# Row normalisation moved from VectorE to ScalarE, and the first tile and the closing additions reordered

### What is the reference?

```python
x = x + _L0_xattn_ref(_layernorm(x), ctx, ctx, w_q, w_kv, w_concat)   # 16 heads of 16, keys = ctx twice
x = x + _L0_ffn_ref(_layernorm(x), router_w, gate_w, up_w, down_w)    # top 2 of 8, hidden 1024
x = x + _L1_xattn_ref(_layernorm(x), ctx, ctx, Wq, bq, Wk, bk, Wv, bv)  # one head of 256
x = x + _L1_ffn_ref(_layernorm(x), gate_w, w1, w2, w3, w1s, w2s, w3s)   # top 2 of 8, hidden 256, plus a shared expert

def _layernorm(x, axis=-1, eps=1e-05):
    return (x - mean(x)) / sqrt(var(x) + eps)

# experts of layer 0: e over 8, w_tok the token's renormalised weight, mean_w its mean over the expert's tokens
h = silu(xf @ gw.T) * (xf @ uw.T)
out = out + mask[:, None] * (h @ dw.T) * mean_w
# layer 1: rows scaled by their score, silu(xe @ w1[e]) * (xe @ w3[e]) @ w2[e], added to the shared expert's output
```

### What does the change do?

It has five parts.

- In the loop of the layer-0 attention VectorE normalised the rows of five groups. For four of them (groups 2 and 3 of the input, groups 0 and 1 of the rows after attention) it is now ScalarE's, as scale * x + bias in four activations, two at `st` 8 and two at `st` 10; GpSimd forms the bias, -mean * scale, in two small operations after the root. Groups 0 and 1 of the rows after attention were normalised at `st` 5.
- The scaling of the layer-1 query weights on VectorE goes from block 38 to block 41. Group 2's rows after attention stay on VectorE, in two halves with another split between them.
- For the first expert tile, VectorE splits the weight blocks 1 to 3 ahead of the gathered rows instead of behind them.
- ScalarE scales and copies the first tile's output behind the rounding of the next tile's weight blocks 4 and 5, instead of ahead of it.
- At the end each of the eight loads of routed rows has a semaphore of its own and is added once it has landed; for groups 2 and 3 the shared expert's part is added last; and the last group is stored in two halves, each once it is complete.

```diff
@@ -162,6 +162,7 @@
         mv1 = {k: sb(f"mv1_{k}", [P, NG, GT, 2]) for k in "ab"}
         rs1 = {k: sb(f"rs1_{k}", [P, NG, GT]) for k in "ab"}
         nm1 = sb("nm1", [P, NG, GT])
+        nm_r = sb("nm_r", [P, NG, GT])
 
 
         mx = sb("mx", [P, NT])
@@ -295,6 +296,10 @@
 
             return ((6, 7), (2, 5))[g][h]
 
+        def y_sem(g, c):
+
+            return (yl_in[g], 32) if c else ((x_first, 32), (x_half, 32), (w_in0, 32), (ws_in, 64))[g]
+
         def landed_late(g, c):
 
             if g < 2:
@@ -571,7 +576,7 @@
 
             def load_y(y_d, g, landing):
                 for c in range(TOP):
-                    sp.dma_start(landing(g, c), rows(y_d, c * NG + g)).then_inc(yl_in[g], 16)
+                    sp.dma_start(landing(g, c), rows(y_d, c * NG + g)).then_inc(y_sem(g, c)[0], 16)
 
             def load_sums(g):
                 sp.dma_start(x_all[:, g * GT:(g + 1) * GT, :], rows(x1_d, g)).then_inc(yl_in[g], 16)
@@ -618,11 +623,14 @@
                 sp.wait_ge(y1_st[t % RING], ring_sum(t, RING))
             for g in range(NG):
                 load_y(y1_d, g, landed_late)
-            for g in range(NG):
+            for g in range(NG - 1):
                 sp.wait_ge(x5_ok, g + 1)
                 sp.dma_start(rows(out_d, g), group(x_all, g)).then_inc(so_st, 16)
-
-            for s, v in ((so_st, 32 * NG), (xn_st, 64 * NG)):
+            for h in range(2):
+                sp.wait_ge(x5_ok, NG + h)
+                sp.dma_start(rows(out_d, NG - 1)[:, 2 * h:2 * h + 2, :], group(x_all, NG - 1)[:, 2 * h:2 * h + 2, :]).then_inc(so_st, 16)
+
+            for s, v in ((so_st, 32 * NG + 16), (xn_st, 64 * NG)):
                 sp.wait_ge(s, v)
 
 
@@ -643,6 +651,12 @@
                 rs = n["rs"][:, k % 2, :]
                 link(g.tensor_scalar(rs, n["mv"][:, :, 1], EPS, None, ALU.add))
                 g.tensor_tensor(rs, rs, mhalf[:, :], ALU.pow).then_inc(n["rstd"], 1)
+
+            def shift_rows(i, n, k):
+
+                pool.wait_ge(n["rstd"], k + 1)
+                link(g.tensor_tensor(nm_r[:, i, :], n["mv"][:, :, 0], n["rs"][:, k % 2, :], ALU.mult))
+                g.tensor_scalar(nm_r[:, i, :], nm_r[:, i, :], -1.0, None, ALU.mult).then_inc(nm0_ok, 1)
 
             link(g.memset(ones[:, :], 1.0))
             g.affine_select(out=ident[:, :], in_=ones[:, :], compare_op=ALU.is_equal, fill=0.0, base=0,
@@ -712,8 +726,11 @@
                     outputs_lo(gr - 1, 1)
                 if st == 6 and gr + 2 < NG:
                     root(na, gr + 2)
+                    shift_rows(gr, na, gr + 2)
                 if st == 2 and gr >= 2:
                     root(nb, gr - 2)
+                    if gr < NG:
+                        shift_rows(gr, nb, gr - 2)
                 if b < NBLK:
                     w = width(UNIT[b], b - FIRST[UNIT[b]])
                     pool.wait_ge(p_ex, b + 1)
@@ -959,6 +976,21 @@
                 act.wait_ge(kv_raw, b + 2)
                 copy(v_hi[:, b, :, :], vraw[:, b, :, :]).then_inc(kv_hi, 1)
 
+            def rows_normed(g, part):
+
+                n, k = (na, g + 2) if g < 2 else (nb, g - 2)
+                if part == 0:
+                    act.wait_ge(nm0_ok, g + 1)
+                    if g < 2:
+                        act.wait_ge(na["mm"], KC * (g + 2))
+                    elif g == 3:
+                        act.wait_ge(xn_st, 32)
+                for j in (2 * part, 2 * part + 1):
+                    ins = s.activation(n["x"][:, j, :], x_all[:, k * GT + j, :], ACT.Identity, bias=nm_r[:, g, j:j + 1],
+                                       scale=n["rs"][:, k % 2, j:j + 1])
+                if part:
+                    ins.then_inc(n["xn"], 1)
+
             rows_hi(0)
             queries_hi(0)
             queries_hi(1, 0)
@@ -1008,6 +1040,8 @@
                     if b >= 4:
                         act.wait_ge(pv_mm, b - 3)
                     s.activation(p_hi[0:w, b % 4, :], ps[0:w, b % 2, :], ACT.Exp, scale=DH ** -0.5).then_inc(p_ex, 1)
+                if st in (8, 10) and g < NG:
+                    rows_normed(g, (st - 8) // 2)
                 if st == 3 and 1 <= g <= NG:
                     outputs_hi(g - 1, 0)
                 if st == 6 and 1 <= g <= NG:
@@ -1020,7 +1054,7 @@
                     act.wait_ge(wc_in, 16 * 2)
                     copy(wc_hi[:, :, :], wraw2[:, :, :]).then_inc(ws0_hi, 1)
             exponents(r0, 1)
-            act.wait_ge(nm0_ok, 1)
+            act.wait_ge(nm0_ok, NG + 1)
             act.wait_ge(xn_st, 32 * (NG - 1))
             for j in range(GT):
                 t = (NG - 1) * GT + j
@@ -1084,10 +1118,15 @@
                         w0_hi(t + 1, q - 1)
                 w0_hi(t + 1, 3)
                 x_hi0(t + 1)
-                y0(t)
+                if t:
+                    y0(t)
+                else:
+                    act.wait_ge(f0["d_mm"], halves(t, 1))
                 if SPAN[t + 1] == 2:
                     w0_hi(t + 1, 4)
                     w0_hi(t + 1, 5)
+                if t == 0:
+                    y0(t)
 
             def single0(t):
                 on = t + 1 < T0
@@ -1368,13 +1407,15 @@
                     ins = v.bn_aggr(n["mv"][:, j, :], n["st"][:, j, :])
                 ins.then_inc(n["var"], 1)
 
-            def normalise(n, k, src):
-
-                dve.wait_ge(n["rstd"], k + 1)
-                for j in range(GT):
+            def normalise(n, k, src, rows_=range(GT)):
+
+                if 0 in rows_:
+                    dve.wait_ge(n["rstd"], k + 1)
+                for j in rows_:
                     ins = v.tensor_scalar(n["x"][:, j, :], src(j), n["mv"][:, j, 0:1], n["rs"][:, k % 2, j:j + 1],
                                           ALU.subtract, ALU.mult)
-                ins.then_inc(n["xn"], 1)
+                if GT - 1 in rows_:
+                    ins.then_inc(n["xn"], 1)
 
             def split_lo(n, k, b0, to=None):
                 d = to or n
@@ -1612,9 +1653,6 @@
                     rows_lo(g + 1)
                 if st == 5 and g + 2 < NG:
                     statistics(na, tile_of(g + 2))
-                if st == 8 and g + 2 < NG:
-                    dve.wait_ge(na["mm"], KC * (g + 2))
-                    normalise(na, g + 2, tile_of(g + 2))
                 if st == 10 and 1 <= g <= NG:
                     residual(g - 1, 0)
                 if st == 0 and g >= 2:
@@ -1638,15 +1676,15 @@
                     widen_sums(HG * g - 1)
                 if st == 4 and g == NG:
                     outputs(HG * g - 1)
-                if st == 5 and 2 <= g < NG or st == 4 and g == NG:
-                    if g >= 3:
-                        dve.wait_ge(xn_st, 32 * (g - 2))
-                    normalise(nb, g - 2, tile_of(g - 2))
+                if st == 4 and g == NG:
+                    dve.wait_ge(xn_st, 32 * (g - 2))
+                    normalise(nb, g - 2, tile_of(g - 2), range(2))
+                    outputs_lo(NG - 1, 1)
+                    normalise(nb, g - 2, tile_of(g - 2), range(2, GT))
                 if st == 5 and g == NG:
                     keep_logits(NG - 2)
                     dve.wait_ge(lg_ok, NG - 1)
                     exceed(r0, 0)
-                    outputs_lo(NG - 1, 1)
                     choose_first(r0, 0)
                 if st == 2 and g == NG + 1:
                     choose_second(r0, 0)
@@ -1667,7 +1705,7 @@
                     dve.wait_ge(l1_in, 96)
                     link(v.tensor_reduce(wq_mean[:, :], w1qT, AX.X, ALU.add))
                     link(v.tensor_scalar(wq_mean[:, :], wq_mean[:, :], 1.0 / D, None, ALU.mult))
-                if b == NBLK - 6:
+                if b == NBLK - 3:
                     for e in range(KC):
                         v.tensor_scalar(w1qT[:, e, :], w1qT[:, e, :], wq_mean[:, e:e + 1], D ** -0.5, ALU.subtract, ALU.mult)
                         ins = v.tensor_copy(bq_rep[:, e, :], bq[:, e:e + 1].to_broadcast([P, P]))
@@ -1864,9 +1902,11 @@
                 if half:
                     ins.then_inc(f0["xt_lo"], 1)
 
+            for b in range(1, G0):
+                w0_lo(0, b)
             x_lo_first(0)
             x_lo_first(1)
-            for b in range(1, NB0):
+            for b in range(G0, NB0):
                 w0_lo(0, b)
             for t in range(T0):
                 (single0, pair0)[SPAN[t] - 1](t)
@@ -2063,25 +2103,40 @@
                 tile1(t)
             turned_lo(T0 - 1)
 
-            def add_last(g):
-
-                dve.wait_ge(yl_in[g], 48)
+            def add_late(g, c):
+
+                dve.wait_ge(*y_sem(g, c))
                 x5g = x_all[:, g * GT:(g + 1) * GT, :]
-                link(v.tensor_tensor(x5g, x5g, landed_late(g, 0), ALU.add))
-                v.tensor_tensor(x5g, x5g, landed_late(g, 1), ALU.add).then_inc(x5_ok, 1)
+                ins = v.tensor_tensor(x5g, x5g, landed_late(g, c), ALU.add)
+                if g < 2 and c:
+                    ins.then_inc(x5_ok, 1)
+                else:
```

(27 more changed lines are left out.)

### What does the profiler show before the change?

How to read it: one execution, slowest core, us unless ns; L and a number is a source line. 1 busy time by engine, 2 the same in 40 slices (tenths; PEclk the granted TensorE clock), 3 DMA queues, 4 the chain that set the end, 5 groups by cost and what they waited for, 6 DMA issues and landing times.

```text
span 753.1 us, 14215 instructions
## 1 busy us (share of the span) xinstructions
PE 701.2 (93%) x4989; PEld 622.0 (83%) x4989; DVE 572.1 (76%) x1008; ACT 483.0 (64%) x831; POOL 338.2 (45%) x325
## 2 busy tenths in 40 slices
PE   6899998989999999999999999999999889999894
PEld 6677775767989988998999898998877558998883
DVE  5887777487878868886868787877878957988747
ACT  3477566435567767766767676767656955887640
POOL 6568668402142334234332433133225755777850
PEclk9999999899999999999999999999999999999997
DMA  5000020157578858886967886886382454555448
GB/s 192 1 2 1 1 84 28 57 187 281 185 215 236 289 167 264 240 280 180 274 195 237 253 261 203 243 264 187 100 275 108 155 154 113 147 147 161 141 132 294
DMA packets 58247, 130.63 MB, mean 173 GB/s; under 512 B 6689, under 2 KB 30242, under 8 KB 58178
## 3 DMA queue, kind: packets, MB, share of 16 engines
q1 hardware_dynamic: 46658, 109.09, 42.7%
q0 software_dynamic: 11232, 20.46, 12.4%
q10 hardware_dynamic: 288, 0.19, 0.1%
HBM read 106.90 MB, written 22.81 MB: 172 GB/s over the span
## 4 chain that ended last, share of the span: by engine, by line
PE 63%; DVE 18%; ACT 6%; issue 6%; DMA 5%; POOL 2%; ACTq 0%; DVEq 0%; POOLq 0%; SPq 0%
PE ps L358 56%; DVE w_lo L1358 6%; ACT w_hi L884 2%; PE ps L2494 2%; DMA xnb<-xm_d,gat 1%; DVE h_lo L1358 1%; POOL y_d L867 1%; PE ps L2451 1%; DVE hf L1801 1%; PE ps L2203 1%; DMA xm_d<-xnb 1%; PE ps L2729 1%; POOL xnb L858 1%; DVE top_t L1452 1%; DMA xnb<-y_d 1%
## 5 line engine op out<-in xcount | busy, mean ns | idle before, releaser
L1358 DVE TENSOR_TENSOR w_lo<-wr,w_hi 128x1024 fp32r<-128x1024 f32 x144 | 175.2, 1222 | 28.9 <-ACT w_hi L884 28.3
L777 POOL DMA_INDIRECT x_d<-ye,sca x39 | 74.5, 1910 | 245.3 <-ACT ye L1060 209.3
L884 ACT ACTIVATE w_hi<-wr 128x1024 fp32r<-128x1024 f32 x144 | 150.7, 1051 | 1.4 <-DMA wr<-in_w 1.4
L358 PE MATMUL ps<-xe_hi,w_hi 128*128 128x256 f32 x480 | 137.4, 286 | 2.0 <-DVE hf L1801 1.7
L358 PE MATMUL ps<-xe_hi,w_lo 128*128 128x256 f32 x488 | 137.8, 283 | 0.0
L358 PE MATMUL ps<-xe_lo,w_hi 128*128 128x256 f32 x480 | 135.8, 283 | 0.0
L358 PEld LDWEIGHTS ps<-xe_hi,w_hi 128*128 128x128 f32 x480 | 92.0, 192 | 5.1 <-DVE xe_lo L1358 3.0
L358 PEld LDWEIGHTS ps<-xe_hi,w_lo 128*128 128x128 f32 x488 | 93.5, 192 | 0.1
L358 PE MATMUL ps<-w_hi,h_hi 128*128 128x256 f32 x312 | 90.9, 291 | 2.6 <-DVE h_lo L1358 2.2
L358 PEld LDWEIGHTS ps<-xe_lo,w_hi 128*128 128x128 f32 x480 | 92.1, 192 | 0.0
L358 PE MATMUL ps<-w_lo,h_hi 128*128 128x256 f32 x312 | 88.2, 283 | 0.0
(11 more groups left out here) (384 smaller groups left out, 1763.2 us busy)
## 6 DMA issues: line engine op xcount, KB each, us to landing
wr<-in_w SPq DMA_DIRECT2D x144, 512.0 KB, 4.9
dr<-in_w1d SPq DMA_DIRECT2D x24, 256.0 KB, 2.9
xn_d<-xnb SPq DMA_DIRECT2D x8, 512.0 KB, 3.3
raw<-in_w1gu SPq DMA_DIRECT2D x8, 512.0 KB, 8.9
x_d<-x_all SPq DMA_DIRECT2D x4, 512.0 KB, 5.5
x_all<-x_d SPq DMA_DIRECT2D x4, 512.0 KB, 4.4
xm_d<-xnb SPq DMA_DIRECT2D x4, 512.0 KB, 4.3
xnb<-y_d SPq DMA_DIRECT2D x4, 512.0 KB, 5.2
```

Of the source, the lines that this page charges most:

```text
L358: return nc.tensor.matmul(out, w, x, start=start, stop=stop, skip_group_check=True)
L777: pool.indirect_dma_start(dst, bass.IndirectOffsetOnAxis(ap=sca[n][:, col + half:col + half + 1], axis=0), ye[:, t % 2, half, :], None, co ...
L884: return s.activation(o, i, ACT.Copy)
L1358: return v.tensor_tensor(o, a, b, ALU.subtract)
```

### How long did it take before?

| what | value |
|---|---|
| median of 3 runs | 753.4 us (753.21 to 757.52) |
| the profiled execution | 754.82 us, span 753.1 us, granted TensorE clock 0.986 |
| TensorE (PE) busy | 701.2 us, 93% |
| VectorE (DVE) busy | 572.1 us, 76% |
| ScalarE (ACT) busy | 483.0 us, 64% |
| GpSimd (POOL) busy | 338.2 us, 45% |
| gather of the first expert tile's rows, in the chain of waits | 3.13 us (175.54 to 178.67) |
| bytes moved | 130.63 MB, mean 173 GB/s |

### What was predicted before the run?

TensorE, busy 93% of the span, was taken to bound nearly all of the kernel, so only its standstills pay. Sum: 753.4 - 4.8 + 1 - 3 - 2 = 744.6 us, range 740 to 750 us.

### What happened to the run time?

Run time went down by 1.2%.

The kernel after takes 744.66 us (median of 4 runs, 743.46 to 747.72), the kernel before beside it 753.62 us. The ratio is 0.988 with a 95% interval of 0.9855 to 0.9906, which is 9.0 us less (7.1 to 10.9). The profiled execution took 744.73 us, its span is 743.0 us at a granted clock of 0.992.

What follows compares the result with a forecast made beforehand.

Steps and rivals of the forecast that it cites:

- The place in attention: Layer-0 attention: TensorE waits 3.3 us for the maxima's copy and 1.5 us for a query split, behind VectorE's row normalisations.
- the attention term: Attention loop: rows moved to ScalarE and scaling three blocks on remove about 4.8 us, less 1 us charged for added operations.
- The charge for the operations added: Exponent loop: sixteen ScalarE activations and eight small GpSimd operations added, charged 1 us of waits.
- The step on the first tile: First expert tile: three of five VectorE weight splits move ahead of the gather's landing; 3.4 us possible, 3 us taken.
- The term on the first tile's output: First expert tile: putting its output behind the next weights adds perhaps nothing.
- The closing term: Tail: additions start about 1 us sooner, the half-size last store ends about 1 us sooner; 2 us less.
- The way to the other side: Activations at blocks 8 and 10 delay exponents, 8 us; waits reappear, early splits hold up rows: about 757 us; no own chance.

### The experiments: what held VectorE in the attention loop

In the trace of the kernel before, the four normalisations of 5.03 us lie beside GpSimd's work. Its timeline there:

```profile
124.35 1.34 POOL L701 TENSOR_TENSOR a_lo<-a,a_hi 128x512 fp32r<-128x512 f32 x1
125.60 2.59 POOL L722 TENSOR_TENSOR p_lo<-p,p_hi 128x512 fp32r<-128x512 f32 x2
```

The chain of waits of the kernel before has VectorE's second instruction of the four start behind exactly these:

```profile
124.28 0.54 DVE xnb L1375
124.82 3.44 issue
128.26 0.44 DVE xnb L1375 x2
```

GpSimd's three operations run from 124.35 to 128.19 us, and VectorE, which waits for no semaphore, goes on at 128.26 us: nearly all of the 5.03 us is one normalisation, held up beside three GpSimd operations in a row. The experiment makes GpSimd's operations short:

```diff
-                    g.tensor_tensor(p_lo[0:w, b % 4, :], p32[0:w, b % 3, :], p_hi[0:w, b % 4, :], ALU.subtract
+                    n = 8 if 34 <= b < 42 else GW
+                    g.tensor_tensor(p_lo[0:w, b % 4, 0:n], p32[0:w, b % 3, 0:n], p_hi[0:w, b % 4, 0:n], ALU.subtract
                                     ).then_inc(p_ls, 1)
```

> The kernel before, with GpSimd's remainder of the exponents in blocks 34 to 41 cut from 512 columns to 8 (the rest of these remainders is left out). Theory: VectorE's four normalisations near 124 us take 5.03 us because each waits for a GpSimd operation in progress; with those operations short they take 1.4 to 2.5 us, and TensorE's wait for the copy of the maxima falls from 3.3 us to under 1 us. Rival: they wait for something else (the store of the rows before, or VectorE's own reads), and stay at 4 to 5 us.

Measured: one execution of 751.34 us. Its timeline of DVE:

```profile
127.89 1.39 DVE L1376 TENSOR_SCALAR xnb<-x_all,mv_b,rs_b 128x256 f32<-128x256 f32 x4
...
130.11 0.68 DVE L1460 CAST q_hi<-ps 4x512 fp32r<-4x512 f32 x1
```

and its waits of PE, 40 to 205 us:

```profile
PE ps L358 <- DVE q_hi L1460: 0.3, 1, 0.3
```

The four take 1.39 us, and TensorE's wait of 3.3 us is 0.3 us. GpSimd's operations were what VectorE waited for. The clock from 130 to 140 us is 1.00 there, too. The Trainium skill, SBUF — State Buffer, section "Who interferes with whom", says that `tensor_scalar` and copies in VectorE's two-port modes and GpSimd's instructions exclude each other for a whole instruction; by this rule a normalisation can wait for a full GpSimd operation, and these traces agree that the two exclude each other (5.03 us beside them, 1.39 us without). The wait here lasted over three operations in a row, though, and not over one.

Then which of the two operations ahead of the copy matters, the rows or the scaling of the query weights? First the scaling moved, and nothing else:

```diff
-                if b == NBLK - 6:
+                if b == NBLK - 3:
```

> The kernel before with only the scaling of the query weights moved from block 38 to block 41; the rows stay on VectorE. Theory: TensorE's wait of 3.3 us for the copy of the maxima shrinks by the scaling's 1.9 us to about 1.4 us, the granted clock does not fall behind it (0.66 from 130 to 140 us before), and the time is 2 to 3.5 us below the kernel before, about 751 us. Rival, that the scaling is a small operation (1.1 us by itself) and only the rows matter: within 1 us of the kernel before.

Measured: 750.97 us beside 754.14 us, ratio 0.9956 (0.9936 to 0.9975), 3.3 us less. TensorE's longest wait for the copy is 1.5 us, and the clock from 130 to 140 us is 1.00. By these figures one line of the diff gives most of the attention part's 5.1 us, though the two intervals (1.9 to 4.8 us, 3.1 to 7.2 us) overlap. Then the reverse, the kernel after with the scaling back at block 38:

```diff
-                if b == NBLK - 3:
+                if b == NBLK - 6:
```

> The kernel after with the scaling of the query weights put back at block 38. Theory: the scaling then waits for GpSimd's operations itself (5 us for its four instructions beside them), the copy of the maxima comes late again, TensorE waits 1.5 to 3 us for it and may lose its clock: 746 to 748 us. Rival, that the move of the rows to ScalarE is what carries the gain: 744.5 to 745.5 us, as the kernel after.

Measured: 746.76 us, ratio 0.9906 (0.9882 to 0.9931), beside 745.2 us of the kernel after in the same runs (ratio 0.99, 0.9871 to 0.9929), a difference that these runs don't resolve. Its timeline of DVE:

```profile
123.70 4.08 DVE L1710 TENSOR_SCALAR xnb<-xnb,wq_mean 128x256 f32<-128x256 f32 x1
...
128.35 0.68 DVE L1500 CAST q_hi<-ps 4x512 fp32r<-4x512 f32 x1
```

With the rows gone, a single scaling of 0.34 us stands still beside GpSimd and takes 4.08 us. The copy follows at 128.35 us, and TensorE waits 1.1 us for it. Either part alone shortens the wait below 2 us; the two together remove it.

### The experiments: the clock behind a wait

A wait of 3.3 us removed, and one of 1.5 us at another place, are 4.8 us; yet block 41's exponents start 4.3 us earlier relative to block 40's (5.7 us apart became 1.5 us), and A shrank by 6.4 us in the profiles. Windows of two microseconds for PE in the kernel before (columns: window, its length, busy, PEclk, DMA share, GB/s):

```profile
128.00:130.00 2.00, 0.63 (x7) 1.00 0.00 0
130.00:132.00 2.00, 0.03 (x1) 0.70 0.85 301
132.00:134.00 2.00, 2.00 (x5) 0.50 1.09 384
134.00:136.00 2.00, 2.00 (x9) 0.50 0.33 109
136.00:138.00 2.00, 2.00 (x7) 0.59 0.01 1
```

and in the kernel with the attention part alone:

```profile
130.00:132.00 2.00, 1.33 (x8) 1.00 0.01 4
132.00:134.00 2.00, 2.00 (x17) 1.00 0.00 0
134.00:136.00 2.00, 2.00 (x13) 1.00 0.00 0
```

Behind the wait of 3.3 us TensorE ran at 0.50, the 1.2 GHz level, for some 6 us (132 to 138), which is nearly 3 us of work lost. The rest of A bears this out: from block 40's exponents to the first comparison it is 35.4 us before and 29.7 us after, 5.7 us less. The removed wait gives 3.3 us of it and the shorter wait for `a_lo` 1.3 us; a new wait of 0.8 us for reciprocals and 0.4 us for the residual take away 1.2 us; 2.3 us are left for the clock. So the wait cost 3.3 us and 2 to 3 us more. That explains why moving the scaling alone, which takes 1.9 us out of the way, is worth 3.3 us. How long the fall lasts varies: in the kernel with the tail part alone, whose attention code is the same, the same wait is followed by 0.74, 0.50 and 0.90 from 132 to 138 us, some 1.7 us lost.

The first tile shows a fall as well. With the early splits GpSimd issues the gather more slowly, TensorE stands still twice for 0.7 to 0.9 us, and its clock falls in this profile. The kernel after:

```profile
173.60:175.60 2.00, 1.26 (x6) 0.88 0.45 129
175.60:177.60 2.00, 2.00 (x9) 0.50 0.64 174
177.60:179.60 2.00, 2.00 (x15) 0.77 0.95 350
```

### The experiments: the first tile

The gather's issue on GpSimd in the kernel after:

```profile
169.12 2.02 POOL L786 DMA_INDIRECT xr<-xn_d,gat  x1 [16.13 <-DVE sca L1781]
171.45 1.67 POOL L786 DMA_INDIRECT xr<-xn_d,gat  x1 [0.30 <-issue]
```

and in the kernel before:

```profile
175.54 1.26 POOL L769 DMA_INDIRECT xr<-xn_d,gat  x1 [16.14 <-DVE sca L1743]
177.10 0.95 POOL L769 DMA_INDIRECT xr<-xn_d,gat  x1 [0.30 <-issue]
```

Three kernels vary this. The splits back behind the rows:

```diff
-            for b in range(1, G0):
-                w0_lo(0, b)
             x_lo_first(0)
             x_lo_first(1)
-            for b in range(G0, NB0):
+            for b in range(1, NB0):
```

> The kernel after with only the three early weight splits put back behind the gathered rows. Theory: GpSimd writes the two gathers' descriptors in about 1.3 and 1.0 us again, the rows land 1.5 us sooner, the granted clock stays at its full level, and TensorE waits about 0.4 us for the second half product instead: 743 to 744.5 us, not slower than the kernel after. Rival, that the early splits are worth what their VectorE time is: 2 to 3 us slower than after, about 747 us.

Measured: 744.42 us (4 runs, 742.62 to 745.62), ratio 0.987 (0.9846 to 0.9893). The gathers' issue takes 1.26 and 0.95 us again, and stretch B falls from 57.7 to 56.1 us, though the splits are back on VectorE's path. TensorE waits 0.39 us for VectorE's product of the first tile. The rest of the first tile's part, the output put behind the next weights, is what gives these 1.6 us (the kernel with the attention part alone, which lacks it, has 57.7 us): in the kernel before, TensorE waited 1.34 us, up to 207.70 us, for a product of VectorE that stood behind those weights, and that wait is gone.

```diff
-            idle_products0(20)
+            idle_products0(30)
```

> The kernel after with 30 instead of 20 unused products of TensorE ahead of the first gathered rows, so that TensorE works until they land. Theory: the granted clock of the first tile is 1.0 instead of 0.93, and the time falls by 0.5 to 1.5 us against the kernel after. Rival, that the first tile is bounded by VectorE: no change.

Measured: 744.52 us, ratio 0.9878 (0.9857 to 0.9898), the time of the kernel after. It was expected 0.5 to 1.5 us below. The clock in 174 to 180 us is 1.00 and B is 56.8 us; the gather still takes 2.02 and 1.68 us. The gain of 0.9 us in B against the kernel after's profile doesn't reach the median, because the kernel after, profiled a second time, kept its clock by itself there (B 56.8 us):

> The kernel after once more, beside the others on one chip: 744 to 745 us. It also shows whether the fall of the granted clock between 30 and 40 us, seen in two of the earlier executions, comes and goes with one program: the theory says that it does, and that it costs 4 us.

Measured: 745.2 us (6 runs, 743.77 to 750.15). So the first tile's clock falls in some executions of one program and not in others. Then one split only, between the landing of the first half of the rows and its use:

```diff
-            for b in range(1, G0):
-                w0_lo(0, b)
+            dve.wait_ge(x0_in, 16)
+            w0_lo(0, 1)
             x_lo_first(0)
             x_lo_first(1)
-            for b in range(G0, NB0):
+            for b in range(2, NB0):
```

> The kernel after with one weight split between the landing of the first half of the gathered rows and its use, and the other two early splits behind the rows. Theory: the descriptors are written at full speed, the gather costs nothing, and the second product's wait of 0.4 us goes: 742.5 to 744 us. Rival: the split delays the rows' own remainder, and the time is that of the kernel after or 1 us more.

Measured: 744.89 us (6 runs, 742.31 to 750.17), ratio 0.9885 (0.9852 to 0.9918). The median is above the 742.5 to 744 us that were expected. B is 55.2 us, 2.5 us less than in the kernel after, with the issue at 1.26 and 0.95 us. But A of this profile is 160.9 us, where the kernel after has 156.9 us with the same code. The windows for PE of this execution:

```profile
30.00:32.00 2.00, 0.95 (x5) 1.00 0.00 0
32.00:34.00 2.00, 2.00 (x16) 0.84 0.01 4
34.00:36.00 2.00, 2.00 (x12) 0.50 0.00 0
36.00:38.00 2.00, 2.00 (x6) 0.50 0.00 0
```

Ahead of them TensorE had waited 1.31 us at 27.5 us and 1.05 us at 30.6 us. Its clock then fell for 6 us. Block 3's exponents started 1.1 us later than in the kernel before, block 5's 4.1 us later, so the fall cost 3 us, not the 4 us expected of it. Other profiles have the same waits and no fall, so it comes in some executions only. The same fall from 30 to 40 us (0.66) is in the profiles of two kernels whose code there is that of the kernel before.

### The experiments: two ways on

GpSimd had become late in the loop, so the remainders of the attention outputs of three groups went from GpSimd to VectorE (GpSimd's calls for them are taken out), beside the single split above:

```diff
+                if st in (5, 8) and 1 <= g < NG:
+                    outputs_lo(g - 1, (st - 5) // 3)
```

> The kernel after, with the remainders of the attention outputs of the first three groups taken by VectorE (0.7 us each) instead of GpSimd (1.3 us each), and with the first tile's split behind the landing of the rows. Theory: GpSimd is late in the attention loop (TensorE waits 3.4 us in all for its widened reciprocals, 1.4 us before the change), so that wait falls to 1 to 2 us, and with the first tile 741 to 743 us. Rival: VectorE's added operations wait for GpSimd's, and hold up its own: 744 us or more.

Measured: 745.93 us, ratio 0.99 (0.9876 to 0.9923), no faster. Its waits of PE, 40 to 200 us:

```profile
PE ps L2258 <- POOL wide L708: 3.7, 7, 1.1
```

The wait that was to fall is 3.7 us instead of 3.4 us. So the theory that GpSimd is simply overloaded is not borne out. The timelines name a cause for one of the seven waits: at 54.6 us GpSimd had itself been idle for 1.42 us (1.18 us before) until ScalarE's exponents came, which stand behind two of the new activations there (1.09 us at 49.92 us). What makes the others late stays open.

The last kernel fills TensorE's two early waits with products that nothing reads, and has the single split:

```diff
+            def unused_scores(b):
+                pe.wait_ge(p_ex, b - 1)
+                for _ in range(4):
+                    mm(ps[:, b % 2, :], k_hi[:, 0, 0:P], q_hi[:, 0, :], True, False)
...
+                if b == 2:
+                    unused_scores(b + 1)
...
+                if b == LAG:
+                    unused_scores(b + 1)
```

> The kernel after, with the first tile's one split behind the landing of the rows, and with four unused products of TensorE in each of its two waits at 27.5 and 30.6 us, behind which the granted clock fell to half in some executions. Theory: that fall no longer comes, so the times over 746 us go, and the first tile's stretch is 2.4 us shorter: 742 to 743 us, with a highest time under 745 us. Rival, that the fall does not hang on what TensorE did just before: the spread stays as it is, and the median is 744 to 745 us.

Measured: 742.15 us, six runs from 741.84 to 743.54, ratio 0.9847 (0.9812 to 0.9881), 11.5 us less than before. Its windows for PE:

```profile
30.00:32.00 2.00, 1.89 (x12) 1.00 0.01 4
32.00:34.00 2.00, 2.00 (x20) 1.00 0.00 0
```

The clock stays at 1.00, A is 157.3 us and B 55.2 us. This is the fastest kernel of the study by its median, and its spread is 1.7 us, against 4.3 us (743.46 to 747.72) and 6.4 us (743.77 to 750.15) of the kernel after. What the products add shows beside the kernel with the same split and without them: 744.89 us, with a spread of 7.9 us. The intervals of the ratios overlap (0.9812 to 0.9881, and 0.9852 to 0.9918), and another kernel without them, that with 30 unused products ahead of the rows, spread by 0.5 us over four runs; so the gain is likely and not shown.

### Why was the prediction right in its sum and wrong in two of its terms?

The forecast was 744.6 us, from 753.4 us, by four terms: 4.8 us less in attention, 1 us more for the operations added there, 3 us less at the first expert tile, 2 us less at the end. The kernel takes 744.66 us against 753.62 us. **The main cause is that TensorE no longer waits, in the attention loop, for VectorE's copy and splits behind row normalisations, of which the costliest was held up by GpSimd:** the attention part alone takes 748.3 us against 754.36 us, a ratio of 0.9932 (0.9904 to 0.9959), 5.1 us of the 9.0 us. The closing part alone gives 1.7 us (ratio 0.9978, 0.9962 to 0.9995). The first tile's part alone gives nothing that can be measured (0.9995, 0.9977 to 1.0012).

Point by point:

- *The place in attention was right.* Four row normalisations took 5.03 us on VectorE, 1.39 us elsewhere, and the copy of maxima behind them held TensorE for 3.3 us. With GpSimd's operations around them cut short they took 1.39 us and TensorE waited 0.3 us: GpSimd had held them. The four ahead of the late query split took 4.13 us, which was not tested by itself. In the kernel after, the copy follows its release at once and both waits (3.7 and 1.5 us in sum) are gone.
- *The size of the attention term was too small: 3.8 us net forecast, 5.1 us measured (3.1 to 7.2), 6.4 us between the two profiles.* The interval holds 3.8 us, so it is the traces that show this. The step took a removed wait at its own length. Behind that wait TensorE's granted clock was 0.50 for some 6 us, 132 to 138 us, and 2 to 3 us were lost with it. Without the wait it stays at 1.00. The step also left out a third wait. TensorE had waited 1.7 us for the last split of the attention outputs, which stood behind four normalisations; with these in two halves and the split between them it waits 0.4 us, a gain of 1.3 us (read from the traces; no run changed this alone). Moving only the scaling of the query weights by three blocks, which takes 1.9 us out of the copy's way, made the kernel 3.3 us faster (ratio 0.9956, 0.9936 to 0.9975).
- *The charge for the operations added was too small in what the rows show.* TensorE's waits for GpSimd's widened reciprocals grew from 1.4 to 3.4 us, and one for the residual from 1.0 to 1.4 us, where 1 us had been charged. Taking other operations off GpSimd did not lower the first (3.7 us), so its cause is open.
- *The step on the first tile failed.* It priced three early weight splits at their length on VectorE's chain, 3 us, because the chain of waits showed five of them in a row. But TensorE's first products need only the split that was always early; it stood still for 0.4 us behind the others, not for 3 us. And the splits ran while GpSimd issued the gather: the two issues took 2.02 and 1.67 us instead of 1.26 and 0.95 us, and the rows came 1.4 us later. With the splits put back in the kernel after, the issues took 1.26 and 0.95 us again and the stretch from the routing's first comparison to the scatter of the second tile was 56.1 us instead of 57.7 us (56.8 us in a second profile of the kernel after, whose clock did not fall there), with the whole at 744.42 us against 744.66 us.
- *The term on the first tile's output was put at nothing, and it is the only gain there.* TensorE had waited 1.3 us at the second tile for weights that ScalarE rounded behind that output. The wait is gone; with the splits late, the same stretch is 1.6 us shorter than before.
- *The closing term held:* 2 us forecast, 1.7 us measured. The first addition starts 1.5 us sooner behind the first load's issue, the last store ends 0.7 us sooner behind the last addition, and the additions take 0.5 us longer in all.
- *The way to the other side did not come about.* ScalarE's 16 activations did not hold up the exponents: at blocks 11 to 20, with the first four activations already in, they start 0.2 us later than before, where 2 us a group had been feared.

That the sum came out is luck in part: the clock and the third wait, missing in the attention term, stood against a gain at the first tile that did not exist. The parts measured alone sum to 7.2 us and the whole to 9.0 us, within their intervals. Of the 10.1 us between the two profiled spans, 1.4 us lie in a stretch of layer 1 that no part of the change touches, and that took 91.2 to 93.6 us over kernels whose code there is one.

### What carries over to other kernels?

A wait of TensorE is to be priced with the clock behind it: look at the granted clock in windows of a few microseconds after each long wait, before and after a change; where a wait can't be removed, try products that nothing reads in it (here 742.15 us with a spread of 1.7 us, against 744.89 us and 7.9 us of the same kernel without them, with intervals that overlap). A chain of waits that names one engine's instructions in a row prices that engine's order, not the wait of the engine that bounds the kernel; read that engine's own waits over the same stretch before a term is set. And before VectorE's work is moved into a gap, look at what GpSimd does in it: both the slow normalisations and the late gather came from that.

### What did the runs show of the hardware?

- One VectorE `TENSOR_SCALAR` of 128x256 takes 0.34 us by itself and took 4.08 us beside three GpSimd operations of 1.3 us in a row. Of four in a row, 5.03 us in all, the second began 3.98 us after the first, when the last of three such operations had ended.
- GpSimd's issue of an indirect gather took 2.02 and 1.67 us beside three VectorE subtractions of two operands in SBUF (128x1024, float32), and 1.26 and 0.95 us in the profiles of all nine kernels without them there; all five with them had the longer ones. The Trainium skill, SBUF — State Buffer, section "Who interferes with whom", infers that such a `tensor_tensor` does not hold up the writing of descriptors. These runs don't bear that out for an indirect gather: its issue as a whole was 0.7 to 0.8 us longer each time. They don't show which part of it waits, or for what.
- The granted clock fell to 0.50 for about 6 us after a single wait of 3.3 us (some 3.4 us in another kernel with the same wait), and in some executions after two waits of 1.3 and 1.05 us close together, which cost 3 us. The same program showed the fall at the first tile in one profile and not in the next (stretch of 57.7 and 56.8 us).
